# Graph attention 2: next slot's logits first, and the softmax totals from ScalarE's accumulator

**Profile.** The page is one execution under the profiler, slowest core; times in us unless marked ns, Lnnn a source line. Parts: engine busy times, 40 slices in busy tenths (PEclk is TensorE's granted clock), DMA queues, the critical chain, the costliest instruction groups (busy, mean ns, idle before and its releaser), DMA issues. The chain is left out here.

```text
span 1678.2 us, 40438 instructions
## 1 busy us (share of the span) xinstructions
PE 1383.1 (82%) x9480; PEld 1193.4 (71%) x9481; DVE 1124.8 (67%) x4563; ACT 968.4 (58%) x2389; POOL 572.6 (34%) x925
## 2 busy tenths in 40 slices
PE   2999979998478888888888888877888599999950
PEld 1777779998257676767666777767777489999950
DVE  3999856665478888888888888755666444444425
ACT  1666646664268877777777777733434234444433
POOL 3787621111211111111111100037777545555540
PEclk9999989999589999999999999988999799999985
DMA  7222210000100000000000000051111222222239
GB/s 214 92 97 87 63 30 1 0 0 1 42 15 15 15 15 15 14 15 14 15 14 15 20 15 9 2 148 46 41 43 39 62 65 71 72 69 71 71 85 250
DMA packets 94612, 82.52 MB, mean 49 GB/s; under 512 B 11062, under 2 KB 79030, under 8 KB 94390
## 3 DMA queue, kind: packets, MB, share of 16 engines
q1 hardware_dynamic: 75302, 57.71, 12.4%
q0 software_dynamic: 8704, 17.91, 3.4%
q10 hardware_dynamic: 10512, 5.90, 1.4%
HBM read 56.50 MB, written 24.20 MB: 48 GB/s over the span
## 5 line engine op out<-in xcount | busy, mean ns | idle before, releaser
L880 PE MATMUL c_po<-c_V,c_ET 128*128 128x129 f32 x2048 | 280.7, 280 | 86.0 <-DVE c_z L685 83.7
L880 PEld LDWEIGHTS c_po<-c_V,c_ET 128*128 128x128 f32 x2048 | 250.2, 192 | 109.3 <-DVE c_z L685 67.8
L787 ACT ACTIVATE c_E<-c_L,c_shift 128x256 f32<-128x256 f32 x512 | 234.1, 511 | 1.4 <-DVE c_shift L740 1.4
L774 ACT COPY c_ET<-c_pe 128x512 f32<-128x512 f32 x256 | 149.4, 584 | 146.5 <-PE c_pe L103 145.3
L652 DVE CUSTOM_DVE_ANT_0 c_L<-c_pk,c_mask 128x256 f32<-128x256 f32 x512 | 208.6, 410 | 13.7 <-PE c_pk L838 13.7
L1503 ACT ACTIVATE e_hT<-e_ph,e_b 128x256 f32<-128x256 f32 x288 | 120.7, 471 | 165.9 <-PE e_ph L1533 164.4
L659 DVE SCALAR_TENSOR_TENSOR c_L<-c_L 128x512 f32<-128x512 f32 x256 | 175.3, 685 | 9.4 <-PE c_pk L838 4.9
L749 POOL TENSOR_TENSOR c_ve<-c_mv,lneps 128x2 f32<-128x2 f32 x32 | 16.3, 510 | 477.4 <-DVE c_mv L731 477.4
L1485 POOL DMA_INDIRECT rows_out<-e_y,e_to x144 | 140.4, 975 | 57.3 <-issue 56.9
L685 DVE SCALAR_TENSOR_TENSOR c_z<-c_po,c_inv,c_z 128x128 f32<-128x128 f32 x448 | 155.4, 347 | 2.2
L103 PEld LDWEIGHTS c_pe<-ident,c_E 128*128 128x128 f32 x1024 | 124.1, 142 | 45.8 <-issue 41.5
(11 more groups left out here) (220 smaller groups left out, 2652.3 us busy)
## 6 DMA issues: line engine op xcount, KB each, us to landing
e_xg<-rows_in SPq DMA_DIRECT2D x72, 129.0 KB
a_AT<-in_adjT SPq DMA_DIRECT2D x32, 256.0 KB, 2.7
WC<-in_WrT SPq DMA_DIRECT2D x32, 256.0 KB, 2.8
c_AN<-in_adj SPq DMA_DIRECT2D x32, 256.0 KB, 2.6
f_y<-rows_out SPq DMA_DIRECT2D x16, 512.0 KB, 6.4
X<-in_x SPq DMA_DIRECT2D x8, 512.0 KB, 7.4
c_head_keys<-c_qkT SPq DMA_DIRECT2D x256, 1.5 KB
out<-X ACTq DMA_DIRECT2D x8, 512.0 KB, 4.2
```

The costliest lines, as they stand in the source:

```text
L774: act.copy(ET[w % 2][:, :], p_e[w % 2][:, :]).then_inc(e_sb, 1)
L787: act.activation(E[par(g)][:, t, h, :], L[par(g)][:, t, h, :], ACT.Exp, bias=shift[par(g)][:, n:n + 1]).then_inc(exped, 1)
L880: mm = nc.tensor.matmul(p_o[i % 2][:, c:c + D + 1], ET[w % 2][:, (2 * k + m) * P:(2 * k + m + 1) * P], V[par(g)][:, m, n % HEADS, :], star ...
```

**Old kernel.**

| what | value |
|---|---|
| median time | 1678.18 us |
| the profiled execution: time, span | 1679.94 us, 1678.2 us |
| busy in the span: PE, DVE, ACT | 82%, 67%, 58% |
| busy in 780 to 820 us: PE, DVE, ACT | 35.00, 33.81, 31.49 us of 40 |
| busy in 820 to 860 us: PE, DVE, ACT | 33.53, 32.98, 31.71 us of 40 |
| granted PE clock in both stretches | 1.00 |

**Reference program.**

```python
feat_proj = (feats @ fc_w + fc_b).reshape(bs, n, HEADS, dim).transpose(0, 2, 1, 3)
q = feat_proj @ q_w + q_b
k = feat_proj @ k_w + k_b
logits = q + jnp.swapaxes(k, -1, -2)
masked = logits + (1.0 - adj_mat[:, None]) * NEG
masked = jax.nn.leaky_relu(masked, negative_slope=0.01)
attn = jax.nn.softmax(masked, axis=-1)
out = attn @ feat_proj
out = out.transpose(0, 2, 1, 3).reshape(bs, n, HEADS * dim)
out = out @ fp_w + fp_b + feats
return jax.nn.sigmoid(out)
```

**Patch.**

1. TensorE's slot w begins with the logits of head w + 1, ahead of `turn(w)`; slot 7 begins with head 0 of the next graph (`at(4)`). 2. The values lose the column of ones. ScalarE's exponentials write their row sums to a new tile `total` by `accum_out`, and VectorE inverts all 16 totals of a graph at once, in slot 2. 3. VectorE's slot has another order: first weighting, first maxima, second weighting, second maxima, `leak`, third weighting, and then the work of other graphs (statistics, `qkT`).

```diff
-        V = two("c_V", [P, TILES, HEADS, D + 1])
+        V = two("c_V", [P, TILES, HEADS, D])
+        total = two("c_total", [P, TILES * HEADS])
...
-                    def invert(g, i):
+                    def invert(g):
 
                         if g:
-                            first, end = GROUPS[i]
-                            dve.wait_ge(attended, count(g, 8, (end + 1) // 2))
-                            if i == 0:
-                                dve.wait_ge(weighted, count(g, 16, back=2))
-                            totals = p_o[i % 2][:, 0:(end - first) * (D + 1)].rearrange("p (h d) -> p h d", d=D + 1)[:, :, D]
-                            dve.reciprocal(inv[par(g)][:, first:end], totals).then_inc(inverse, 1)
+                            dve.wait_ge(exped, count(g, 16))
+                            dve.wait_ge(weighted, count(g, 16, back=2))
+                            dve.reciprocal(inv[par(g)][:, :], total[par(g)][:, :]).then_inc(inverse, 1)
...
                             if n == GROUPS[i][0]:
-                                dve.wait_ge(inverse, count(g, 6, i + 1))
+                                dve.wait_ge(inverse, count(g, 1))
+                                dve.wait_ge(attended, count(g, 8, (GROUPS[i][1] + 1) // 2))
...
-                        invert(g, i)
+                        if w == 2:
+                            invert(g7)
                         if not g and w:
                             leak(w - 1)
+                        weigh(g, n)
                         maxima(w, 0)
-                        weigh(g, n)
-                        if g and w:
-                            leak(w - 1)
                         if w == 5 and g0:
                             dve.wait_ge(stats, count(g0, 4, TILES))
                             dve.wait_ge(scale, count(g0, 4, back=2))
                         weigh(g, n + 1)
+                        maxima(w, 1)
+                        if w == 5 and (h := g0):
+                            for t in range(TILES):
+                                dve.bn_aggr(mv[par(h)][:, t, :], st[par(h)][:, t, :]).then_inc(stats, 1)
+                        if g and w:
+                            leak(w - 1)
+                        if n + 2 < end:
+                            weigh(g, n + 2)
                         if w == 2:
...
-                        maxima(w, 1)
-                        if w == 5 and (h := g0):
-                            for t in range(TILES):
-                                dve.bn_aggr(mv[par(h)][:, t, :], st[par(h)][:, t, :]).then_inc(stats, 1)
-                        if n + 2 < end:
-                            weigh(g, n + 2)
...
+                                act.wait_ge(inverse, count(g, 1, back=2))
                             for n in (2 * w, 2 * w + 1):
                                 t, h = n // HEADS, n % HEADS
-                                act.activation(E[par(g)][:, t, h, :], L[par(g)][:, t, h, :], ACT.Exp, bias=shift[par(g)][:, n:n + 1]).then_inc(exped, 1)
+                                act.activation(E[par(g)][:, t, h, :], L[par(g)][:, t, h, :], ACT.Exp, bias=shift[par(g)][:, n:n + 1],
+                                               accum_out=total[par(g)][:, n:n + 1]).then_inc(exped, 1)
...
                     for w in range(8):
+                        logits(*((g5, w + 1) if w < 7 else (g4, 0)))
                         turn(w)
-                        logits(w)
                         if w:
                             attend(w - 1)
```

More of the change, by code:

```diff
@@ L561, in gnn1 @@
         head_keys = two("c_head_keys", [P, HEADS, NODES], BF16)
-        V = two("c_V", [P, TILES, HEADS, D + 1])
-        gnn1_weights(nc, outer, values_w, qk_w, qk_c, out_c, minus, part1, part2, queriesT, head_keys, V, raw, raw_in)
+        V = two("c_V", [P, TILES, HEADS, D])
+        gnn1_weights(nc, outer, values_w, qk_w, qk_c, out_c, minus, part1, part2, queriesT, head_keys, raw, raw_in)
         AN = two("c_AN", [P, TILES, NODES])
@@ L674, in weigh @@
                             t, i = n // HEADS, group_of(n)
-                            c = (n - GROUPS[i][0]) * (D + 1)
+                            c = (n - GROUPS[i][0]) * D
                             if n == GROUPS[i][0]:
-                                dve.wait_ge(inverse, count(g, 6, i + 1))
+                                dve.wait_ge(inverse, count(g, 1))
+                                dve.wait_ge(attended, count(g, 8, (GROUPS[i][1] + 1) // 2))
                             if n % HEADS == 0:
@@ L826, in body, with logits @@
                 def body(at):
-                    g5, g6, g7 = at(5), at(6), at(7)
-                    def logits(h):
-                        if g := g5:
+                    g4, g5, g6, g7 = at(4), at(5), at(6), at(7)
+                    def logits(g, h):
+                        if g:
                             if h == 0:
@@ L879, in attend @@
                                 for m in range(2):
-                                    mm = nc.tensor.matmul(p_o[i % 2][:, c:c + D + 1], ET[w % 2][:, (2 * k + m) * P:(2 * k + m + 1) * P],
+                                    mm = nc.tensor.matmul(p_o[i % 2][:, c:c + D], ET[w % 2][:, (2 * k + m) * P:(2 * k + m + 1) * P],
                                                           V[par(g)][:, m, n % HEADS, :], start=(m == 0), stop=(m == 1))
@@ L906, in _, with gnn1_weights @@
                 sweep4(pe, 7, body)
-def gnn1_weights(nc, outer, values_w, qk_all, qk_c, out_c, minus, part1, part2, queriesT, head_keys, V, raw, weights_in):
+def gnn1_weights(nc, outer, values_w, qk_all, qk_c, out_c, minus, part1, part2, queriesT, head_keys, raw, weights_in):
     with ExitStack() as ctx:
@@ L953, in _ @@
                 for b in range(2):
-                    pool.memset(V[b][:, :, :, D], 1.0)
                     pool.tensor_copy(head_keys[b][:, :, :], pick_query[:, :].unsqueeze(2).to_broadcast([P, HEADS, NODES]))
```

**Forecast.** The prediction took a new ring per pair as the bound: 26.5, 2.6, 9 and 1.5 us make 39.6 against 40.4 us; over 16 pairs 12 us, plus a little in the last graphs, gave 1665 us, range 1637 to 1694.

**Effect.** The edit cost 1.2% of the run time.

The change made the kernel slower. Four executions of the changed kernel have a median of 1696.79 us (1695.67 to 1698.62), the kernel before, on the same chips, 1675.93 us. The ratio is 1.0123 (95% interval 1.011 to 1.0136). The prediction was 1665 us, with a range up to 1694 us.

What follows compares the result with a forecast made beforehand.

Steps and rivals of the forecast that it cites:

- the ring of logits, maxima, weighting and value product: Graph attention 2, TensorE and VectorE: these waits cost the rest of a graph's 20.2 us; value product idle 2.9 us a graph.
- reading the accumulator: ScalarE's exponentials: each read delays the next activation by 0.10 us, 1.6 us a graph, raising ScalarE to about 17.6 us.
- logits(0) would wait some 5 us in slot 7: Head of slot 7, every second graph: TensorE stalls for key and query moves, some 5 us a pair.
- the time from the write of `qkT` to logits(0): Between VectorE's slot 4 and TensorE's slot 7: 9 us until the moves land.
- the new ring of a pair: From logits(0) to the next pair's logits(0): 38 us, with uneven slots 39.6 us, against 40.4 before.
- 13 slots: TensorE or ScalarE work from logits(0) to the value product that lets VectorE's slot 4 start: about 26.5 us.
- uneven slots: Allowance of 1.5 us a pair added to the 38 us of the new ring.
- The counter-case named: ScalarE, at 17.6 us, fails to catch up after each stall: 41.4 us a pair, 1694 us; slower had chance 0.28.
- The wait for the moves: TensorE at logits(0) in slot 7: 39.6 us a pair and 1665 us with moves, 37 us and 1625 us without.

**Why the prediction was wrong.**

TensorE's work on a graph comes in eight slots, 0 to 7; logits(0) are the logits of head 0; `qkT` holds the queries and keys, made for two graphs (a pair) at once; a ring is a chain of waits that ends where it began.

The main cause of the loss: logits(0) of the next graph were put at the head of slot 7, and in every second graph their queries and keys are not there yet. TensorE waits about 4.7 us a pair for small moves, and the idle time costs it the clock. With head 0 alone put back into slot 0 the kernel took 1647.4 us (ratio 0.984); with two of the eleven moves, which makes the logits wrong and leaves every other instruction as it is, it took 1600.4 us (0.955); with TensorE kept busy during the wait 1673.5 us (0.9985); as changed it takes 1696.8 us (1.012).

Laid end to end, the runs give the price of each part. Against 1675.9 us before, cutting the moves in the old kernel gives 11 us, all in the first graphs. The change on top of that gives 64 us (1664.4 to 1600.4). The wait for all moves costs 73 us, the first graphs' share among them (1600.4 to 1673.5, the clock held up), the low clock behind it 23 us (1673.5 to 1696.8). That is 21 us slower.

- That the ring of logits, maxima, weighting and value product binds the kernel, and that the change opens it, was right. TensorE's idle time before the value product fell from 35.8 to 1.8 us in 250 us. With TensorE's old order alone put back the wait returned, and the kernel took 1683.0 us.
- That reading the accumulator delays ScalarE's next activation by 0.10 us, and leaves it nearly level with TensorE, was right: 0.09 us, and with two moves TensorE is busy 258 and ScalarE 250 of 270 us. It is not what costs: with the old totals in the new orders the kernel took 1706.2 us, 9 us more.
- That logits(0) would wait some 5 us in slot 7 for query and key moves was right (4.7 us), and so was the time from the write of `qkT` to logits(0): 9 us forecast, 9.4 measured (797.63 to 807.04 us).
- What failed was the length of the new ring of a pair: from logits(0) through 13 slots, 26.5 us; from there to the next write of `qkT`, 2.6 us; 9 us for the moves; and 1.5 us for uneven slots, 39.6 us in all. In the steady part a pair takes 42.6 us. From one logits(0) at 807.04 us to the next write of `qkT` at 840.95 us are 33.9 us, where 26.5, 2.6 and 1.5 us make 30.6.
- One part of that was not in the sum: the granted clock. In this stage's steady part nothing in the kernel before stops TensorE for 4.7 us, and its clock there is 1.00; the prediction took every slot at that clock and gave no reason. With needless products in the stall the clock stayed at 1.00 and the time was 1673.5 us, inside the range (1637 to 1694 us); the low clock took it out of the range, to the slower side.
- The other part is that the 13 slots were taken too short. With the moves cut to two, where nothing waits for them, a pair takes 36.3 us (238 exponentials in 270 us), which makes 29.5 us for 13 of its 16 slots by even shares. With 2.6 us for slot 4 and 1.4 us for the clock (23 us in 16 pairs) that is 33.5 of the 33.9 us. The prediction gave no row for its 26.5 us, and its own figures for the work of a graph make more: 28.1 us by TensorE's 17.3 us, 28.6 by ScalarE's 17.6. It also left out a halt of VectorE of some 3 us once in four graphs, which the trace shows in both kernels; with two moves the pairs with a halt take 37.5 us between writes of `qkT`, the others 35.8.
- That 1673.5 us lies within 0.6% of the 1665 us forecast is partly luck. With the clock held up a steady pair still took 41 us between writes of `qkT`, where 39.6 were forecast and the kernel before takes 40.6. What it gained lay where the pipeline fills: the second interval between writes of `qkT` fell from 41.7 to 36.5 us.
- The counter-case named, a pair of 41.4 us and 1694 us, came close in its time but not by its mechanism. It had ScalarE fail to catch up; with two moves ScalarE did the same work in a stage of 35.2 us a pair.
- The wait for the moves was priced at 40 us (1665 us with them, 1625 us without). It measures 96 us (1696.8 to 1600.4 us): 23 are the low clock, some 11 the first graphs.

**What to carry to other kernels.**

When an operation is moved ahead in an engine's order, look up the arrival of each of its inputs, for each phase of a loop that alternates, and not only for the usual one: the early logits of seven heads were worth 36 us here (1683.0 to 1647.4 us), and the eighth, whose input comes by eleven moves in a row every second graph, cost 49 us (to 1696.8). A stall on TensorE costs more than its length if the granted clock falls behind it; price it with the slow stretch that follows, here 4.7 us and another 1.4. And a wait that is hidden under an engine's other waits can become the limit as soon as those others go. The kernel before never waited for the moves in its steady part; with head 0 back in slot 0 and the other logits early, TensorE waits 1.7 us a pair for them, and all of the moves still cost 47 us (1647.4 to 1600.4 us, some 11 of them in the first graphs).

**What the runs showed of the hardware that was not expected.**

The kernel ran faster with needless work on TensorE. Nine products that nobody reads, put into each wait of 4.7 us, kept the granted clock at 1.00 where it was 0.92 without them, and made the kernel 23 us faster. Waits of 1.7 to 1.8 us, with head 0 in slot 0, left a mean clock of 0.99.

A float32 product of 128 x 256 stands in the trace as two matmuls, and nine of them took 4.05 us, 0.45 us each; a plan for filler has to be sized from the trace.

VectorE halts once in four graphs at the head of slot 0, in the kernel before and after alike, with the exponentials named as releaser. Before:

```profile
741.04 0.18 DVE L669 RECIPROCAL c_inv<-c_po 128x3 f32<-128x3 f32 x1 [2.83 <-ACT c_E L787]
...
822.23 0.18 DVE L669 RECIPROCAL c_inv<-c_po 128x3 f32<-128x3 f32 x1 [2.81 <-ACT c_E L787]
```

After:

```profile
745.56 0.35 DVE L684 SCALAR_TENSOR_TENSOR c_z<-c_po,c_inv,c_z 128x128 f32<-128x128 f32 x1 [3.04 <-ACT c_E L788]
...
830.97 0.35 DVE L684 SCALAR_TENSOR_TENSOR c_z<-c_po,c_inv,c_z 128x128 f32<-128x128 f32 x1 [3.15 <-ACT c_E L788]
```

The hardware loop's body holds four graphs, and these halts stand four graphs apart. The exponentials that VectorE waits for by its program are those of the iteration before, and they had ended (at 736.9 us before, at 743.4 us after), so the releaser named can't be the whole cause. At the head of slot 0 of other graphs VectorE waits 1.2 us for logits in the kernel before (at 761.17 us) and 1.4 us in the changed one (at 787.45 us), so some 1.6 us are the halt's own. From 736 to 742 us the queue of instructions moved two pieces, 0.02 MB, in the kernel before, so the jump back and the loading of code are a possible cause. That was not tried, and the cause stays open.
